# Adaptive-layernorm transformer block: two-step fp4 rounding with own buffers, two buffers for the turned products, and a reworked first-batch prologue

**Profile.** One profiled execution on the slowest core, in us unless ns is written; L12 is line 12 of the kernel. 1 busy time (PEld: TensorE's weight loads), 2 busy tenths in 40 slices (PEclk: granted clock), 3 DMA queues, 4 the chain that ended last, 5 costly groups with the idle time before them and its releaser, 6 DMA issues.

```text
span 287.4 us, 5707 instructions
## 1 busy us (share of the span) xinstructions
PE 223.2 (78%) x2057; PEld 113.0 (39%) x2057; DVE 222.3 (77%) x634; ACT 191.0 (66%) x299; POOL 33.4 (12%) x39
## 2 busy tenths in 40 slices
PE   8665998798679686988698869886987988552843
PEld 6332233244334332444344234443443544331532
DVE  5697419488965898989969999698288769888882
ACT  2258687378767876986779766977897898331420
POOL 6000001442005105020001211400000000000000
PEclk9999599599999999999999979999999999995575
DMA  7910000256710003747000163490000000000000
GB/s 201 230 51 3 2 0 3 55 113 125 132 19 2 2 0 110 113 122 102 2 0 3 48 138 44 128 140 3 11 0 11 11 1 13 0 9 9 9 0 27
DMA packets 18329, 14.34 MB, mean 50 GB/s; under 512 B 2606, under 2 KB 17776, under 8 KB 18288
## 3 DMA queue, kind: packets, MB, share of 16 engines
q1 hardware_dynamic: 16924, 13.75, 22.9%
q10 hardware_dynamic: 1376, 0.20, 0.5%
HBM read 8.18 MB, written 5.77 MB: 49 GB/s over the span
## 4 chain that ended last, share of the span: by engine, by line
DVE 39%; PE 37%; ACT 13%; issue 11%; DVEq 0%; ACTq 0%
PE ps_o L677 11%; ACT probs L874 8%; PE scores L642 6%; DVE qr L1114 3%; DVE qr L1115 3%; DVE qn L1110 3%; DVE amax L1104 3%; PE scores L518 3%; PE ps_f L728 2%; DVE qm L1113 2%; DVE qm L1112 2%; DVE hid L1229 2%; PE ps_f L744 2%; DVE prod L1219 2%; PE ps_t L687 2%
## 5 line engine op out<-in xcount | busy, mean ns | idle before, releaser
L874 ACT ACTIVATE probs<-scores 128x1024 f32<-128x1024 f32 x128 | 127.0, 1027 | 30.7 <-PE scores L642 30.3
L677 PE MATMUL ps_o<-probs,v_sb 128*32 128x256 f32 x1024 | 72.1, 396 | 1.2 <-ACT oT L881 0.7
L642 PE MATMUL scores<-q_stack,k_stack 51*128 51x256 bf16 x512 | 44.1, 278 | 16.0 <-ACT probs L874 13.0
L677 PEld LDWEIGHTS ps_o<-probs,v_sb 128*32 128x32 f32 x1024 | 28.4, 111 | 35.9 <-issue 18.2
L642 PEld LDWEIGHTS scores<-q_stack,k_stack 51*128 51x128 bf16 x512 | 18.1, 95 | 45.9 <-ACT probs L874 26.4
L905 ACT ACTIVATE sig<-sig 128x352 f32<-128x352 f32 x16 | 7.9, 494 | 19.2 <-DVE sig L1223 19.2
L728 PE MATMUL ps_f<-wgu,xqT 128*128 128x352 f32 x40 | 16.5, 495 | 3.8 <-DVE x L1238 3.8
L711 PE MATMUL ps_t<-ident,n 128*128 128x128 f32 x16 | 3.8, 326 | 17.2 <-DVE o_tok L1161 9.3
L687 PE MATMUL ps_t<-ident,oT 128*128 128x128 f32 x64 | 14.2, 303 | 2.8 <-DVE x L1178 1.6
L744 PE MATMUL ps_f<-wd_gated,hqT 128*128 128x128 f32 x90 | 15.0, 310 | 1.4 <-ACT hqT L887 1.4
L1327 POOL TENSOR_TENSOR rot_sq<-rot 128x512 f32<-128x512 f32 x6 | 6.2, 1041 | 83.9 <-DVE rot L1034 83.9
(11 more groups left out here) (167 smaller groups left out, 383.0 us busy)
## 6 DMA issues: line engine op xcount, KB each, us to landing
stack_scratch<-parts SPq DMA_DIRECT2D x36, 128.0 KB, 2.4
q_stack<-stack_scratch SPq DMA_DIRECT2D x6, 384.0 KB, 6.7
k_stack<-stack_scratch SPq DMA_DIRECT2D x6, 384.0 KB, 6.2
x_sb<-in_L_attn_x SPq DMA_DIRECT2D x4, 256.0 KB, 7.0
out_dram<-x SPq DMA_DIRECT2D x16, 64.0 KB, 2.7
pick<-row_picks SPq DMA_DIRECT2D x1, 384.5 KB, 4.1
cos<-cos_rows SPq DMA_DIRECT2D x1, 256.0 KB, 4.1
sin<-sin_rows SPq DMA_DIRECT2D x1, 256.0 KB, 4.2
```

What stands on the lines that cost most here:

```text
L642: ins = pe.matmul(sc[:, j, i % 2, at:at + L // 2], head_rows(k_stack, b % 2, h, K_ROWS)[:, kt * P:(kt + 1) * P], head_rows(q_stack, b % 2, ...
L677: ins = pe.matmul(ps_o[32 * i:32 * i + 32, 0:L // 2], v_sb[:, b % 2, kt * H + 4 * g + i, :], probs[:, (2 * n + j) % 4, i % 2, at:at + L // 2],
L874: act.activation(probs[:, n % 4], sc[:, j], ACT.Exp).then_inc(s_exp, 1)
```

**Old kernel.**

- median of 3 runs: 291.24 us (291.17 to 295.02)
- the profiled execution: 290.05 us, span 287.4 us
- PE / DVE / ACT / POOL busy: 223.2 / 222.3 / 191.0 / 33.4 us
- first and last start of a softmax exponential (128 of them): 27.9 and 242.1 us, 1025 ns each
- mean granted clock of TensorE: 0.928

**Computes.**

```python
def fp4_quant_dequant(x):                 # blocks of 16 along the last dim
    scale = max(max|x_block| / 6, 1e-12)
    return GRID[searchsorted(MID, |x / scale|)] * sign(x) * scale   # 0 .5 1 1.5 2 3 4 6

mod = (silu(c) @ wmod).reshape(4, 6, 1, 128)          # sa ca ga sb cb gb
h = layernorm(x) * (1 + ca) + sa                      # x: (4, 512, 128)
q, k, v = h @ w_qkv.T + b_qkv                         # 16 heads of 8
q, k = rms_norm(rope(q)) * q_gamma, rms_norm(rope(k)) * k_gamma
x = x + ga' * (softmax(q k^T / sqrt(8)) v @ w_out.T + b_out)
h = layernorm(x) * (1 + cb) + sb
g, u = fp4(h) @ fp4(w_gate).T, fp4(h) @ fp4(w_up).T   # 352 wide
x = x + gb' * (fp4(silu(g) * u) @ fp4(w_down).T)      # ga', gb': |.| at least 0.25
```

**Change tried.**

- Prologue of batch 0: q and k of RoPE's partner lanes come from a second matmul with pairwise swapped weights (w_pair, copied by ScalarE) in place of a shuffle on VectorE; the casts of the bf16 parts 1 and 2 move from VectorE to ScalarE; VectorE takes q and k in turn step by step. All queries, but only the keys of the first head group, are picked before the first scores; the six other key tiles are picked in ticks 0 and 1 of batch 0 and copied by VectorE in ticks 2 and 3. Weights are turned ahead of x, and the matmuls on ones that stand between are placed otherwise.
- Rounding in the feed-forward: one function is split into scale_blocks and round_blocks, with separate work buffers for the layer's input (x_*) and for the hidden tile and the weights (h_*). The input is scaled and rounded in steps with ticks of their own; for a hidden tile both have the same tick.
- hqT, the turned hidden product, has two buffers, so its copy waits for the down product of two tiles ago.
- The tick tables of every stage are changed. A set of hidden tiles is one tile (set_size returns 1).

```diff
-LN1_STATS, LN1_RSTD, LN1_APPLY, X_TURN, X_MODULATE = 0, 0, 1, 3, 3
-FIRST_PROJECT, FIRST_VALUES = (3, 7), (9, 10)
-PROJECT = (FIRST_PROJECT, (7, 13), (5, 13), (5, 13))
-FIRST_STEPS = (1, 2, 5, 5, 8, 10, 5)
-STEPS = (1, 3, 5, 5, 6, 9, 3)
+LN1_STATS, LN1_RSTD, LN1_APPLY, X_TURN, X_MODULATE = 1, 2, 2, 4, 3
+PROJECT = (None, (6, 13), (5, 13), (5, 13))
+STEPS = (1, 1, 5, 5, 6, 1, 0)
 TERMS, SQUARE, SUM_SQUARES, RMS, NORMALISE, SPLIT, PARTS = range(7)
-VALUES = (FIRST_VALUES, (20, 31), (25, 25), (18, 19))
-PICK, BOUND = (14, 16), 16
+VALUES = (None, (20, 31), (20, 22), (18, 20))
+LATE_PICK, LATE_COPY = (0, 1), (2, 3)
+SECOND = (0, 2, 3, 4, 6)
 
 
 
 COPY, TURN, DIVIDE, C_TURN, C_COPY, PROJECT_OUT, RESIDUAL = range(7)
-LN2_STATS, LN2_RSTD, LN2_APPLY, QUANTISE, XQ_TURN, XQ_COPY, FIRST, PITCH = range(7, 15)
-FIRST_A = (0, 1, 2, 4, 5, 7, 8, 9, 9, 11, 12, 15, 17, 20, 8)
-FIRST_B = (0, 1, 2, 4, 4, 8, 7, 7, 8, 10, 10, 14, 17, 18, 8)
-HALF_A = (0, 1, 2, 3, 5, 6, 7, 8, 9, 9, 12, 13, 16, 18, 8)
-HALF_B = (0, 1, 2, 4, 4, 6, 7, 7, 8, 9, 12, 14, 15, 18, 8)
-LAST_A = (0, 2, 3, 3, 3, 6, 8, 8, 9, 9, 9, 14, 16, 18, 7)
-LAST_B = (0, 0, 1, 6, 3, 7, 7, 8, 9, 10, 12, 14, 15, 14, 7)
-
-UP, GATE, COPY_UP, EXP, CAP, SIGMOID, HIDDEN, H_TURN, H_COPY, DOWN, COPY_OUT, STORE = range(12)
-TILE = (0, 2, 0, 3, 4, 4, 6, 12, 13, 15, 15, 38)
-LATE_TILE = (2, 5, 3, 5, 2, 5, 7, 14, 13, 18, 22, 29)
-
-MOD_ROWS, MOD_SPREAD, CLEAR_SECOND, GATED_OUT, GATED_DOWN, BASE = 0, (4, 6, 7, 12), 8, 12, (30, 33), 20
-W_SCALE, W_TURN, W_COPY = (11, 15, 23), (15, 23, 31), (22, 28, 34)
+LN2_STATS, LN2_RSTD, LN2_APPLY, QUANTISE, XQ_ROUND, XQ_TURN, XQ_COPY, FIRST, PITCH = range(7, 16)
+FIRST_A = (0, 2, 3, 4, 4, 5, 9, 9, 9, 10, 11, 11, 14, 15, 20, 8)
+FIRST_B = (0, 1, 2, 2, 2, 6, 7, 7, 8, 8, 9, 9, 14, 17, 18, 8)
+HALF_A = (0, 1, 2, 3, 4, 6, 7, 7, 10, 9, 15, 15, 16, 17, 18, 8)
+HALF_B = (0, 2, 2, 4, 5, 7, 7, 7, 7, 9, 9, 10, 14, 16, 18, 8)
+LAST_A = (0, 2, 3, 3, 3, 6, 7, 7, 8, 9, 10, 11, 14, 16, 18, 6)
+LAST_B = (0, 1, 1, 2, 2, 4, 3, 4, 4, 5, 5, 6, 8, 8, 10, 4)
+
+UP, GATE, COPY_UP, EXP, CAP, SIGMOID, HIDDEN, ROUND, H_TURN, H_COPY, DOWN, COPY_OUT, STORE = range(13)
+TILE = (0, 2, 0, 3, 3, 4, 6, 6, 12, 13, 15, 15, 36)
+LATE_TILE = (0, 2, 0, 2, 3, 3, 7, 7, 13, 14, 16, 16, 34)
+
+MOD_ROWS, MOD_SPREAD, CLEAR_SECOND, GATED_OUT, GATED_DOWN, BASE, OUT_BIAS = 3, (6, 8, 9, 11), 11, 26, (31, 36), 27, 14
+W_SCALE, W_TURN, W_COPY = (8, 15, 22), (21, 24, 27), (20, 25, 33)
...
-        amax = sb("amax", [P, WQ // QB])
-        bscale = sb("bscale", [P, WQ // QB])
-        bshrunk = sb("bshrunk", [P, WQ // QB])
-        brecip = sb("brecip", [P, WQ // QB])
-        qn = sb("qn", [P, WQ])
-        qm = sb("qm", [P, WQ])
-        qr = sb("qr", [P, WQ])
+        XQ_BLOCKS, H_BLOCKS = T // 2 * (C // QB), max(2 * (I // QB), NI * P // QB)
+        xq_work = [sb(f"x_{n}", [P, XQ_BLOCKS]) for n in ("amax", "bscale", "bshrunk", "brecip")]
+        xq_work += [sb(f"x_{n}", [P, XQ_BLOCKS * QB]) for n in ("qn", "qm", "qr")]
+        h_work = [sb(f"h_{n}", [P, H_BLOCKS]) for n in ("amax", "bscale", "bshrunk", "brecip")]
+        h_work += [sb(f"h_{n}", [P, H_BLOCKS * QB]) for n in ("qn", "qm", "qr")]
...
-        hid = sb("hid", [P, NH * QB])
+        hid = sb("hid", [P, 2 * NH * QB])
-        hqT = sb("hqT", [P, NI, P])
+        hqT = sb("hqT", [P, 2, NI, P])
...
+            def project_pair(s):
+
+                pe.wait_ge(s_pair, 1)
+                pe.matmul(p_bank(0, (Q_PAIR, K_PAIR)[s]), w_pair[:, s, :], hT[:, :], start=True, stop=True).then_inc(s_p_full, 1)
...
+            def pick(bank, s, e, g):
+
+                rows = slice(QP * g, QP * (g + 1))
+                for i in range(3):
+                    ins = pe.matmul(bank, picks[rows, s, i, e, :], parts[rows, s, i, :], start=(i == 0), stop=(i == 2))
+                return ins
+
+            def pick_queries():
+
+                pe.wait_ge(s_pick, 16)
                 for e in range(2):
-                    if s:
-                        pe.wait_ge(s_built_act, (2, 6)[e])
-                        if e == 0:
-                            keep_streaming(3)
-                    elif e:
-                        pe.wait_ge(s_rms_read, 2)
-                        pe.wait_ge(s_terms, 2)
+                    if e:
                         pe.wait_ge(s_v, 1)
                     for i in range(3):
-                        pe.wait_ge(s_parts[s], parts_done(0, i))
+                        pe.wait_ge(s_parts[0], parts_done(0, 2))
                         for g in range(4):
                             rows = slice(QP * g, QP * (g + 1))
-                            ins = pe.matmul(pick_bank(e, g), picks[rows, s, i, e, :], parts[rows, s, i, :],
+                            ins = pe.matmul(pick_bank(e, g), picks[rows, 0, i, e, :], parts[rows, 0, i, :],
                                             start=(i == 0), stop=(i == 2))
                     ins.then_inc(s_built, 1)
+
+            def pick_first_keys():
+
+                pe.wait_ge(s_parts[1], parts_done(0, 2))
+                pe.wait_ge(s_built_act, 1)
+                for e in range(2):
+                    pick(sc[:, 0, e], 1, e, 0).then_inc(s_built, 1)
+
+            def pick_late_keys(n):
+
+                if n:
+                    pe.wait_ge(s_late_kept, n)
+                for i in range(3):
+                    for m in range(n, n + 3):
+                        if i == 0 and n == 0:
+                            if m < 2:
+                                pe.wait_ge(s_built_act, (2, 4)[m])
+                            else:
+                                pe.wait_ge(s_built_dve, 4)
+                        g, e = late_rows(m)
+                        rows = slice(QP * g, QP * (g + 1))
+                        ins = pe.matmul(late_bank(m), picks[rows, 1, i, e, :], parts[rows, 1, i, :],
+                                        start=(i == 0), stop=(i == 2))
+                        if i == 2:
+                            ins.then_inc(s_late, 1)
...
-                    pe.wait_ge(s_built_act, 9)
-                    pe.wait_ge(s_built_dve, 3)
+                    pe.wait_ge(s_built_act, 3)
+                    pe.wait_ge(s_built_dve, 2)
+
+            def group_ready(g):
+
+                if g:
+                    pe.wait_ge(s_built_act, 4)
+                    pe.wait_ge(s_built_dve, g + 1)
+                    pe.wait_ge(s_late_kept, 2 * g)
...
+            weights_turn()
+            modulation_a()
+            x_turn(0)
+            pe.wait_ge(s_w_T, 1)
+            project(0, 0)
+            project_pair(0)
+            project(0, 1)
+            sum_squares(0, 0)
+            project_pair(1)
+            sum_squares(0, 1)
+            values(0)
+            pe.wait_ge(s_flag, 1)
+            unsafe = pe.value_load(flag[0:1, 0:1], min_val=0, max_val=1)
+            keep_streaming(8)
+            pick_queries()
+            pick_first_keys()
+            pe.wait_ge(s_built_dve, 1)
+            keep_streaming(2)
+            for b in range(B + 2):
+                if b < B:
                     with pe.If(unsafe > 0):
...
+            def first_part(s):
+
+                act.wait_ge(s_normed, s + 1)
+                act.activation(parts[:, s, 0, :], rot[:, s, :], ACT.Copy).then_inc(s_parts[s], 1)
+
+            def second_part(s):
+
+                act.wait_ge(s_first_rest, s + 1)
+                act.activation(parts[:, s, 1, :], rest[:, s, :], ACT.Copy).then_inc(s_parts[s], 1)
...
+            def picked_queries(e):
+
+                act.wait_ge(s_built, e + 1)
                 if e == 0:
-                    for half in range(2 - s):
-                        act.activation(pair_rows(stack, 0, half), sc[:, half], ACT.Identity,
-                                       bias=bias).then_inc(s_built_act, 1)
-                else:
-                    for g in range(4 - 2 * s):
-                        act.activation(stack[:, 0, 2 * g + 1, :], pick_bank(1, g), ACT.Identity,
-                                       bias=bias).then_inc(s_built_act, 1)
+                    act.activation(pair_rows(q_stack, 0, 0), sc[:, 0], ACT.Copy).then_inc(s_built_act, 1)
+                    act.wait_ge(s_built, 2)
+                act.activation(q_stack[:, 0, 2 * e + 1, :], pick_bank(1, e), ACT.Copy).then_inc(s_built_act, 1)
+
+            def picked_first_keys():
+
+                act.wait_ge(s_built, 3)
+                act.activation(k_stack[:, 0, 0, :], sc[:, 0, 0], ACT.Identity, bias=guard_ones).then_inc(s_built_act, 1)
...
-                if T * f + t:
-                    act.wait_ge(s_d_full, T * f + t)
-                act.activation(hqT[:, :, :].rearrange("p n c -> p (n c)"), ffn_banks[f, "h", t][:, 0:NI * P],
+                if T * f + t >= 2:
+                    act.wait_ge(s_d_full, T * f + t - 1)
+                act.activation(hqT[:, t % 2].rearrange("p n c -> p (n c)"), ffn_banks[f, "h", t][:, 0:NI * P],
...
+            turned = ps_f[:, 0:2 * P].rearrange("p (i c e) -> p i c e", i=2, e=2)
```

(191 more changed lines are left out.)

187 lines of the change are left out of this document (80 added, 107 removed).

**Estimate beforehand.** Three stretches had their own limits: VectorE's chain in prologue and tail, TensorE with little room in attention's first ticks. 291.2 - 4.0 + 1.5 - 1.0 - 0.5 - 2.5 = 284.7 us, range 280.0 to 289.5.

**Outcome.** New time over old: 1.0245, so slower.

| | before | changed kernel |
|---|---|---|
| first comparison, median | 293.06 us (291.17 to 295.02, 4 executions) | 299.12 us (298.31 to 301.07, 4 executions) |
| ratio, 95% interval | | 1.0245 [1.0188, 1.0301] |
| the profiled execution | 290.05 us, span 287.4 us | 301.07 us, span 299.2 us |
| mean granted clock there | 0.928 | 0.899 |
| second comparison on another chip, median | 293.61 us (290.36 to 297.14, 25) | 292.32 us (291.16 to 298.94, 10) |

What follows compares the result with a forecast made beforehand.

Steps and rivals of the forecast that it cites:

- The first scores 4.0 us earlier: Prologue, mostly VectorE's chain: shuffles 1.4 us, key copies 2.0 and 0.6 net for the rest, first scores at about 23.5 us.
- 1.5 us given back by the late keys: First ticks of attention: six key copies and 18 picking matmuls fall there, TensorE having little room; costs 1.5 us.
- A prologue without gaps keeps the clock up, 1.0 us gained: Prologue and first ticks of attention: fewer idle stretches of TensorE may keep the granted clock up, giving about 1 us.
- The middle 0.5 us better, since only the order changes: Middle of the kernel: VectorE's amount of rounding stays, only its order and waits change; gain 0.5 us.
- The tail 2.5 us shorter: Tail, VectorE's chain: sigmoid waits of 1.7 us hidden, shorter gaps between last tiles, second hqT buffer; 2.5 us in all.
- The rival, 294 us, by tables that line up badly and a lower clock for some 10 us more: New tick tables: in-order engines wait on each other, eating the prologue's gain; about 294 us, no chance of its own given.

**Why the prediction was wrong.**

The prediction was 284.7 us, a gain of over 2%; the recorded result is 299.1 us, and ten further executions of the same kernel give 292.3 us against 293.6 us before. Neither is in the range of 280.0 to 289.5 us.

**The main cause of the 299.1 us is the level of TensorE's clock in batch 0, which differs between executions of the same program.** In the profile of the first comparison TensorE ran at the lower level for 24.0 us of the stretch from 24 to 64 us; in the second profile of the same kernel not at all. From the first exponential to the first one of batch 1 the first execution took 63.9 us and the second 54.8 us: 9.1 us apart, with the same instructions and prologues 1.1 us apart, while the spans differ by 8.4 us (299.2 and 290.8 us). Two more profiles with the same batch 0 stand between, 57.2 us with 7.2 us at the lower level and 59.6 us with 13.6 us. The four times of the first comparison came at mean clocks of 0.899 to 0.910 and lay at 298.3 to 301.1 us; nine of the ten of the second came at 0.913 to 0.932 and lay at 291.2 to 294.4 us, the tenth at 0.907 and 298.9 us. The kernel before has this as well: 287.6 us at 0.946 and 298.2 us at 0.894. So 1.0245 is the ratio of four executions of one kind, and not the cost of the change in general. But whether the change makes such executions more frequent or dearer is open: none of the 55 executions of the kernel before took longer than 298.2 us, and five of the 14 of the changed kernel did.

What decides the level was not settled. The Trainium skill, "TensorE: Matmul & The Clock Gate", Part 1, says that the gate judges activity on a schedule of its own, "free-running", which doesn't restart with the kernel, so that the moment at which the clock rises varies from run to run. The traces agree for the opening, where the same 14 matmuls took 6.06 and 4.88 us, 1.2 us apart. Five profiles have the same prologue and the same matmuls up to the fall, and the opening goes with the fall near 27 us in all of them: the clock fell there in the two with an opening of 6.06 and 6.23 us, and not in the three with 4.88, 4.91 and 4.94 us. That both hang on one thing fits and is only argued. Matmuls put into the two waits of 0.90 and 0.52 us ahead of the fall left the median at 292.4 us.

In the second comparison the change is no gain either: 1.3 us in the medians, within what the comparison can't tell from nothing, where 6.5 us were forecast. The second profile, 3.4 us longer than that of the kernel before, shows where the lead goes: 4.7 us ahead at the first exponential, it is 4.6 us ahead at the first of batch 1, 2.6 us at the first of batch 3, and 1.8 us behind at the 125th. (These are read from single starts; sums can be off by 0.1 us.) Step by step:

- *The first scores 4.0 us earlier.* Right: 3.6 us in the first profile, 4.7 us in the second (first exponential at 24.3 and 23.2 us instead of 27.9).
- *1.5 us given back by the late keys.* Too small. The first four exponentials took 7.6 us at the full clock and 9.5 us where the clock fell as the picking matmuls began; the kernel before took 6.7 us, so 0.9 and 2.8 us back there alone. Over all of batch 0, the kernel before took 54.7 us from the first exponential to the 33rd, with 13.6 us at the lower level between 24 and 64 us. With the new prologue and the same 13.6 us it was 59.6 us (the profile in which the layer input of batches 1 and 2 is rounded early): 4.9 us back, more than the 3.5 us that this profile had won at the first exponential. With all keys picked ahead of the first scores it was 52.7 us (again 13.6 us at the lower level, part of it before the first exponential), so the late keys are a large part of this; what the other side work of batch 0 adds, whose tables changed too, isn't separated.
- *A prologue without gaps keeps the clock up, 1.0 us gained.* This step failed, by sign in the one profile and by size in the other. The lower clock between 24 and 64 us was 13.6 us before, then 24.0 and 0 us. The second profile had its lower clock later instead, 24.6 us between 64 and 240 us where the kernel before had 3.5. And what the full clock saved in batch 0 there only paid for what the step above gave back: 54.8 us against 54.7.
- *The middle 0.5 us better, since only the order changes.* Failed, and mostly in batch 3. Batches 1 and 2 took 116.1 and 117.5 us against 115.5 before; the first 28 exponentials of batch 3 took 45.0 and 44.9 us against 40.4. One row of the tables is shown to count there, in both directions. Put back alone in the changed kernel (the layer input rounded three ticks earlier, its turn and copy two and one) it made that stretch 41.2 us; put alone into the kernel before, with rounding in two steps, it made it 46.3 us instead of 40.4. In both pairs the longer stretch also has some of the lower clock, 3 to 7 us, and the shorter one none; with the tables of batch 3 and the tail set back and this row late, it took 43.7 us without any lower clock. In the kernel before with this row VectorE does a hidden tile before it frees the bank that TensorE waits for (3.4 us), and the scores stand behind that in order (5.7 us of ScalarE). That kernel took 301.6 us. But putting the row back in the changed kernel gave 293.9 us, no gain over 292.3: batches 1 and 2 and the tail took longer in its profile, and why is open. With the old prologue all the new tables took 297.2 us against 292.8 us with the old ones, rounding in two steps in both; there, too, the profile with the new tables has more of the lower clock from 64 to 240 us, 14.1 against 3.5 us, and how much of the loss is order and how much is clock isn't separated.
- *The tail 2.5 us shorter.* All of it failed. The waits named did shrink (sigmoids 1.7 to 1.2 us, last down product 3.0 to 2.0 us), but behind the last exponential VectorE now waits 1.5 us for the last projection and 0.9 us for a sigmoid ahead of a product, waits that the kernel before didn't have. From the 125th exponential to the end it was 48.7 us before, 49.8 us in the first profile and 50.4 us in the second. Setting the tables of batch 3 and the tail back changed the median by 0.3 us.
- *The rival, 294 us, by tables that line up badly and a lower clock for some 10 us more* is what happened in kind. The first profile has 10.4 us more of it between 24 and 64 us and 10.6 us more from 64 to 240 us.

The two steps with their own buffers, alone, measured 292.8 us against 293.8 us: no visible effect.

**What to carry to other kernels.**

Look at the granted clock, execution by execution, before a difference of 1 to 3% is explained by the code: here one and the same kernel took 291 to 301 us, and four executions in a row fell on one side. Start the comparison again on another chip when the profiles differ in clock by stretch. In a program with in-order engines, rounding that feeds a shared bank must finish ahead of the long piece of other work: three ticks later, with no instruction added, the kernel took 301.6 us instead of 293.6, some of it by a lower clock. A lead won in a prologue is worth what the next stretch leaves of it; count it at the start of each batch and at the end, not at the first scores.

**What the runs showed of the hardware.**

I had not expected how large the effect of the clock's timing is. In four profiles with the same batch 0, the stretch from its first exponential to the first of batch 1 took 54.8, 57.2, 59.6 and 63.9 us with 0, 7.2, 13.6 and 24.0 us at the lower level: 0.33 to 0.38 us for each. And which stretch gets it changed between two executions of identical instructions whose prologues differ by 1.1 us.
